# Spectral layer and 3x3 convolution on eight cores: the row transform of ky 0 to 15 moved into the multiplication

### What does this kernel compute?

```python
def _gn(v, G=32, eps=1e-5):                      # group norm, 2 channels in a group
    m = jnp.mean(g, axis=(1, 2, 4), keepdims=True); s = jnp.var(g, axis=(1, 2, 4), keepdims=True)
    return ((g - m) / jnp.sqrt(s + eps)).reshape(v.shape)
# the spectral layer: 64 x 32 modes, each with its own 64 x 64 complex matrix
u_ft = jnp.fft.rfft2(u, axes=(1, 2))
top = einsum('bxyi,ioxy->bxyo', u_ft[:, :32, :32, :], w_pos)
bot = einsum('bxyi,ioxy->bxyo', u_ft[:, h - 32:, :32, :], w_neg)
irfft2(out_ft, s=(h, w), axes=(1, 2))
# the whole
x = x + spectral(_gn(x))
x = x + conv3x3(_gn(x), kernels)
```

### Which lines change?

`om` is laid out by halves of ky, and 32 values (16 ky, real and imaginary) of four channels fill the 128 columns of one product. For ky 0 to 15 the row transform is made in eight small units in phase M, after the multiplications of ky 20 to 27, and moved by ScalarE into the partitions 0 to 31 and 64 to 95 of `th`, which is now allocated from the start. For this the weight slots become 15, and the constants `eh` are loaded earlier. For ky 16 to 31 four units are left: three in the fill, one in block 2 of the loop, whose eight moves stand in blocks 2 and 3. Each unit now takes eight moves of 32 partitions in place of four of 64. `wt` moves to PSUM, and the two conversions of the taps go from GpSimd to ScalarE and VectorE.

```diff
-SLOTS = 16
+SLOTS = 15
...
-        om = sb("om", [P, C // 2, 2, 2, NKY])
+        om = sb("om", [P, 2, C, 2, NKY // 2])
+        th = sb("th", [P, H // ROWS, ROWS // 2, C])
...
-            for n in range(NX, SLOTS):
-                if n == NX + 4:
-                    sync.wait_ge(turned, NTR + GIVEN)
+            for n in (8, 9, 10, 11, 14, 12, 13):
+                if n == 12:
+                    sync.wait_ge(hdft_done, NHG + GIVEN)
...
+    EARLY_FROM, EARLY_BANK, EG = 20, 3, 4
+    EARLY = C // QUARTERS // EG * 2
...
-            sync.dma_start(cst[:, LATE_CONST:], cst_in[:, LATE_CONST:]).then_inc(late_consts_in, 16)
+                if n == NBK * (EARLY_FROM - 4):
+                    sync.dma_start(cst[:, LATE_CONST:EH_END], cst_in[:, LATE_CONST:EH_END]).then_inc(eh_in, 16)
+            sync.dma_start(cst[:, EH_END:], cst_in[:, EH_END:]).then_inc(late_consts_in, 16)
...
+            def early_over_kx(j):
+
+                m, g = j // (EARLY // 2), j % (EARLY // 2)
+                if j == 0:
+                    pe.wait_ge(eh_in, 16)
+                    pe.wait_ge(cross_evac, 4)
+                    pe.wait_ge(squares_done, 2)
+                else:
+                    pe.wait_ge(early_taken, j)
+                for i in range(EG):
+                    last = nc.tensor.matmul(ps[:, EARLY_BANK, i * P:(i + 1) * P], om[:, 0, QUARTERS * (EG * g + i):QUARTERS * (EG * g + i + 1), :, :].rearrange("p a f y -> p (a f y)"),
+                                            con("eh")[:, m * P:(m + 1) * P], start=True, stop=True)
+                last.then_inc(early_done, 1)
+
             for n in range(NKY):
                 multiply(n)
+                if 0 <= n - EARLY_FROM < EARLY:
+                    early_over_kx(n - EARLY_FROM)
                 if group_at(n) is not None:
                     turn_modes(group_at(n))
...
+            def take_early(j):
+
+                m, g = j // (EARLY // 2), j % (EARLY // 2)
+                act.wait_ge(early_done, j + 1)
+                for a in range(QUARTERS):
+                    src = ps[32 * a:32 * a + 32, EARLY_BANK, :].rearrange("p (i m e r) -> p e m r i", i=EG, e=2, r=ROWS // 2)
+                    for e in range(2):
+                        at = QUARTERS * EG * g + a
+                        last = nc.scalar.activation(th[64 * e:64 * e + 32, 16 * m:16 * m + 16, :, at:at + QUARTERS * (EG - 1) + 1:QUARTERS], src[:, e, :, :, :], ACT.Copy)
+                last.then_inc(early_taken, 1)
+
             for n in range(NKY):
+                if 0 <= n - EARLY_FROM < EARLY:
+                    take_early(n - EARLY_FROM)
                 if group_at(n) is not None:
                     take_modes(group_at(n))
...
-    T_BANKS = (4, 6, 2, 6, 4, 6, 2, 2)
-    T_ACT = (2, 4, 5, 6, 7)
-    T_AT = {2: 6, 5: 7}
+    T_BANKS = (4, 6, 2, 2)
+    T_DVE = (2, 4, 0, 0)
+    T_AT, TAKE_AT = {2: 3}, {2: (0, 4), 3: (4, 8)}
+    PIECES = [(a, e) for a in range(QUARTERS) for e in range(2)]
...
-        wt = sb("b_wt", [P, NP, 4, C])
+        wt = ps[:, W_BANK:W_BANK + 2, :].rearrange("p b (a q o) -> p (b a) q o", a=2, q=4)
...
-        y_bank_of = lambda h: 2 if h in (1, 3) else 0
+        y_bank_of = lambda h: 2 if h == 2 else 0
...
             over_kx(0)
             over_kx(1)
-            group_sums()
+            norm_sum()
             over_kx(2)
-            over_kx(3)
-            over_kx(4)
             over_ky(0)
-            over_kx(5)
             over_ky(1)
             over_ky(2)
-            keep_running(8)
             over_ky(3)
-            keep_running(10)
+            keep_running(12)
...
             take_t(0)
-            take_t(1)
             root_sd()
+            take_t(1, 4, 6)
             root_fro()
+            take_t(1, 6, 8)
             take_t(2)
-            take_t(3)
-            take_t(4)
+            high_taps()
             high_first(0)
             high_first(1)
-            take_t(5)
+            high(1)
             for k in range(NBLK):
                 plus_minus(k)
-                if k == 0:
-                    high(1)
                 if k + 2 < NH:
                     high(k + 2)
-                if k in T_AT:
-                    take_t(T_AT[k])
+                if k in TAKE_AT:
+                    take_t(3, *TAKE_AT[k])
...
-            take_t(0)
+            take_t(0, 0, 2)
             variance()
-            take_t(1)
+            take_t(1, 0, 1)
             frobenius()
+            take_t(1, 1, 4)
             scales()
-            centre()
-            take_t(3)
             dve.wait_ge(cleared, 1)
             add_pixels(0)
+            centre()
             add_pixels(1)
+            low_taps()
             low_first(0)
             low_first(1)
```

More of the change, by code:

```diff
@@ L27 @@
 NX = 8
-SLOTS = 16
+SLOTS = 15
+ROOM_SLOTS = 8
 RUN = 8
@@ L44 @@
 LATE_CONST = CW["eh"][0]
+EH_END = CW["eh"][1]
 def constants():
@@ L70, in constants @@
     f = np.concatenate([np.cos(a) * twice, -np.sin(a) * twice], 0)
+    f = f.reshape(2, 2, NKY // 2, W).transpose(1, 0, 2, 3).reshape(2 * NKY, W)
     put("fi", np.concatenate([f, f], 0))
@@ L94 @@
 LAST_BANK = 3
+QUARTERS = 4
 class Chain:
@@ L137, in program @@
         stat = sb("stat", [P, 3])
-        late_consts_in = sem("late_consts_in")
+        late_consts_in, eh_in = sem("late_consts_in"), sem("eh_in")
         with ExitStack() as ctx_am:
-            room = ctx_am.enter_context(nc.sbuf_tensor("room", [P, SLOTS // 2 * SLOT_WORDS], F32))
-            late = ctx_am.enter_context(nc.sbuf_tensor("late", [P, SLOTS // 2 * SLOT_WORDS], F32))
+            room = ctx_am.enter_context(nc.sbuf_tensor("room", [P, ROOM_SLOTS * SLOT_WORDS], F32))
+            late = ctx_am.enter_context(nc.sbuf_tensor("late", [P, (SLOTS - ROOM_SLOTS) * SLOT_WORDS], F32))
             x_in = [sem(f"x_in{u}") for u in range(NX)]
@@ L146, in program @@
             setup(nc, x, cst_in, ker, ps, cst, con, ones, halves, taps, w_sq, xt, x_in)
-            phase_a(nc, x, w_all, ps, con, ident, ones, mean0, dev0, room, late, xt, xc, om, oc, x_in, w_in)
-            phase_m(nc, w_all, cst_in, late_consts_in, ps, cst, con, ident, ones, taps, mean0, dev0, room, late, xc, om, oc, terms, stat, w_in)
-        phase_b(nc, x_b, out, late_consts_in, ps, con, halves, taps, w_sq, dev0, om, oc, xc, terms, stat)
+            phase_a(nc, x, w_all, ps, con, ident, ones, mean0, dev0, room, late, xt, xc, om, th, oc, x_in, w_in)
+            phase_m(nc, w_all, cst_in, late_consts_in, eh_in, ps, cst, con, ident, ones, taps, mean0, dev0, room, late, xc, om, th, oc, terms, stat, w_in)
+        phase_b(nc, x_b, out, late_consts_in, ps, con, halves, taps, w_sq, dev0, om, th, oc, xc, terms, stat)
 def load_x(eng, x, xt, x_in, n):
@@ L159, in weight_slot @@
     u = n % SLOTS
-    half = (room, late)[u // (SLOTS // 2)]
-    return half[:, u % (SLOTS // 2) * SLOT_WORDS:(u % (SLOTS // 2) + 1) * SLOT_WORDS]
+    part, at = (room, u) if u < ROOM_SLOTS else (late, u - ROOM_SLOTS)
+    return part[:, at * SLOT_WORDS:(at + 1) * SLOT_WORDS]
 def setup(nc, x, cst_in, ker, ps, cst, con, ones, halves, taps, w_sq, xt, x_in):
@@ L231, in _, with phase_a @@
             nc.vector.tensor_copy(w_sq[:, :], ps[:, 2, 0:1])
-def phase_a(nc, x, w_all, ps, con, ident, ones, mean0, dev0, room, late, xt, xc, om, oc, x_in, w_in):
+def phase_a(nc, x, w_all, ps, con, ident, ones, mean0, dev0, room, late, xt, xc, om, th, oc, x_in, w_in):
     CB = 4
@@ L257, in phase_a @@
         acc = late[:, 3 * chunk:4 * chunk]
-        gw = late[:, 4 * chunk:4 * chunk + C * P].rearrange("p (c k) -> p c k", c=C)
-        gh_halves = (om[:, :, :, :, :].rearrange("p o a f y -> p (o a f y)").rearrange("p (c k) -> p c k", k=P), sb("a_gh", [P, C // 2, P]))
+        gw = th[:, :, :, :].rearrange("p h r c -> p (h r c)").rearrange("p (c k) -> p c k", c=C)
+        gh_halves = (om[:, :, :, :, :].rearrange("p h o f y -> p (h o f y)").rearrange("p (c k) -> p c k", k=P),
+                     late[:, 4 * chunk:6 * chunk].rearrange("p (c k) -> p c k", k=P))
         gh = lambda c, n: gh_halves[c // (C // 2)][:, c % (C // 2):c % (C // 2) + n, :]
@@ L520, in turned_modes, with phase_m @@
             for f in range(2) for a in range(2)]
-def phase_m(nc, w_all, cst_in, late_consts_in, ps, cst, con, ident, ones, taps, mean0, dev0, room, late, xc, om, oc, terms, stat, w_in):
+def phase_m(nc, w_all, cst_in, late_consts_in, eh_in, ps, cst, con, ident, ones, taps, mean0, dev0, room, late, xc, om, th, oc, terms, stat, w_in):
     TQ = 4
@@ L544, in phase_m @@
     PIECES = [(4 * p, 4 * p + 4) for p in range(7)] + [(28, 31), (31, 32)]
+    YH = NKY // 2
+    EARLY_FROM, EARLY_BANK, EG = 20, 3, 4
+    EARLY = C // QUARTERS // EG * 2
     CROSS_ORDER = (1, 2, 3, 0, 4, 5, 6, 7, 8)
@@ L561, in phase_m @@
         last_reduced = sem("last_reduced")
+        early_done, early_taken = sem("early_done"), sem("early_taken")
+        own = lambda n: om[:, n // YH, :, 0, n % YH]
         block = ctx.enter_context(nc.Block())
@@ L620, in cross_modes @@
```

(85 more changed lines are left out.)

### Where does the old version spend its time?

The page is one execution under the profiler, slowest core; times in us unless marked ns, Lnnn a source line. Parts: engine busy times, 40 slices in busy tenths (PEclk is TensorE's granted clock), DMA queues, the critical chain, the costliest instruction groups (busy, mean ns, idle before and its releaser), DMA issues. The chain is left out here.

```text
span 498.3 us, 5977 instructions; the slowest of 8 cores (494.5 to 498.3 us)
## 1 busy us (share of the span) xinstructions
PE 401.5 (81%) x2270; PEld 176.3 (35%) x2270; DVE 405.9 (81%) x500; ACT 177.2 (36%) x195; POOL 228.5 (46%) x110
## 2 busy tenths in 40 slices
PE   1786698446545667668889979999999999999995
PEld 1221364111201211011229735554444544445442
DVE  3677683699999786667676579999999999999995
ACT  0676521100100020002005565775555555555561
POOL 0066500000000000000000899999999999999960
PEclk9989998697979575566999999999999999999999
DMA  8999999999999999999946334445555545552232
GB/s 235 335 339 339 350 340 344 333 329 346 331 345 341 339 345 337 334 339 336 329 167 187 119 119 137 145 145 168 169 162 163 166 165 161 163 160 86 84 120 103
DMA packets 23196, 119.04 MB, mean 239 GB/s; under 512 B 2112, under 2 KB 2368, under 8 KB 10880
## 3 DMA queue, kind: packets, MB, share of 16 engines
q1 hardware_dynamic: 23168, 118.66, 71.8%
HBM read 101.74 MB, written 16.91 MB: 238 GB/s over the span
## 5 line engine op out<-in xcount | busy, mean ns | idle before, releaser
L1283 POOL TENSOR_TENSOR b_vb<-b_yb 128x1024 f32<-128x1024 f32 x31 | 109.9, 3545 | 0.0
L1289 POOL CAST b_wh<-b_wt 128x1024 f16<-128x1024 f32 x1 | 1.0, 1037 | 214.3 <-DVE b_wt L1184 214.3
L1212 DVE SCALAR_TENSOR_TENSOR b_zl<-b_vb,b_sc,b_zh 128x2048 f16<-128x2048 f32 x31 | 84.1, 2713 | 3.1 <-ACT b_zh L1083 3.1
L1005 PE MATMUL ps<-b_zh,b_wh 128*128 128x512 f16 (+2 forms) x288 | 77.1, 356 | 4.0 <-DVE b_zl L1212 1.7
L1005 PE MATMUL ps<-b_zl,b_wh 128*128 128x512 f16 (+2 forms) x288 | 76.8, 355 | 0.0
L1005 PE MATMUL ps<-b_zh,b_wl 128*128 128x512 f16 (+2 forms) x288 | 76.7, 355 | 0.0
L1099 ACT ACTIVATE b_pm<-ps,stat,b_sc 128x512 f32<-128x512 f32 (+1 forms) x66 | 47.1, 763 | 78.8 <-DVE b_ob L1233 66.5
L595 PE MATMUL ps<-room,cst 128*32 128x512 f32 x256 | 43.8, 792 | 38.4 <-DVE cst L715 23.8
L1083 ACT ACTIVATE b_zh<-b_vb,b_sc 128x2048 f16<-128x2048 f32 x31 | 61.9, 1998 | 14.5 <-POOL b_vb L1285 14.5
L723 DVE TENSOR_TENSOR m_picked<-ps,cst 128x512 f32<-128x512 f32 x62 | 41.9, 699 | 27.1 <-PE ps L595 26.2
L726 DVE TENSOR_REDUCE om<-m_picked 128x64 f32<-128x1024 f32 x31 | 59.7, 1925 | 1.1
(11 more groups left out here) (156 smaller groups left out, 415.6 us busy)
## 6 DMA issues: line engine op xcount, KB each, us to landing
room<-w_all SPq DMA_DIRECT2D x32, 1024.0 KB, 13.0
late<-w_all SPq DMA_DIRECT2D x32, 1024.0 KB, 12.7
room<-x SPq DMA_DIRECT2D x16, 1024.0 KB, 18.7
b_xt<-x_b SPq DMA_DIRECT2D x16, 1024.0 KB, 7.0
out<-b_ob SPq DMA_DIRECT2D x32, 512.0 KB, 3.1
cst<-constants SPq DMA_DIRECT2D x1, 552.5 KB, 4.2
cst<-constants SPq DMA_DIRECT2D x1, 357.5 KB, 11.7
kw<-kernels SPq DMA_DIRECT2D x1, 144.0 KB, 5.3
```

Of the source, the lines that this page charges most:

```text
L1005: last = nc.tensor.matmul(ps[:, CV + i, at * PH:(at + len(pairs)) * PH], w[:, part, 2 * side:2 * side + 2, :].rearrange("p q o -> p (q o)" ...
L1212: v.scalar_tensor_tensor(z_slot(zl, h), v_slot(h), col["rstd"], z_slot(zh, h), ALU.mult, ALU.subtract).then_inc(z_lo, 1)
L1283: nc.gpsimd.tensor_tensor(vb[:, h % VB, :, 0:2, :], cols[:, :, :, 0:PH], cols[:, :, :, 1:1 + PH], ALU.subtract)
```

### What were the times without the change?

| | |
|---|---|
| time, median of 2 runs | 501.15 us (500.01 to 502.29) |
| the profiled execution's time / its span | 500.04 us / 498.3 us |
| TensorE busy | 401.5 us (81%) |
| VectorE busy | 405.9 us (81%) |
| ScalarE busy | 177.2 us (36%) |
| GpSimd busy | 228.5 us (46%) |
| DMA, mean over the span | 239 GB/s, 119.04 MB |
| chain that ended last, TensorE's share | 42% |

### Faster or slower?

The kernel now needs 1.3% more time.

| | before | changed |
|---|---|---|
| time, median | 501.05 us (10 runs) | 507.29 us (11 runs) |
| ratio to before, 95% interval | | 1.0127 (1.0094 to 1.0159) |
| profiled execution: time / span | 500.04 / 498.3 us | 506.75 / 505.0 us |
| spans of the eight cores | 494.5 to 498.3 us | 501.8 to 505.0 us |
| TensorE, VectorE busy | 401.5, 405.9 us | 403.8, 416.6 us |

The change made the kernel slower by about 6 us. One of the 11 executions of the changed kernel took 545.64 us, with the four cores of one die at a granted clock of about 0.80; the ratio is taken without it. The first view is busy time by stretch in the changed kernel (PE, PEld, DVE, ACT, POOL, then the granted clock, the DMA share and GB/s); its first and last lines answer to the earlier trace rows. The middle one lies in the fill; the fourth line is the same stretch of the kernel before.

The account below looks back on a forecast made before the run. The weight stream was taken to set the pace up to 265 us, moves the fill, and a busy TensorE the loop. Constants +0.4, fill -3.3, loop -2.0 gave -4.9 us: 496.3 us, range 492.5 to 500.0.

Parts of the forecast that it names:

- The early units fit into idle time: Up to 265 us: eight early units, about 8 us of TensorE and 25 us of ScalarE, fit into idle time.
- the constants loaded earlier: Ahead of the last weights: 0.13 MB of constants cost about 0.4 us at the weight stream's rate.
- The rival that the prediction named: Multiplication held up by fewer slots and ScalarE's long moves; weight stream halts three slices, about 505 us; no separate chance.
- Ten moves and two roots, 6.4 us, then the first over_ky at 273.3 us: Fill: ScalarE's moves and roots end 3.7 us earlier; allowing 0.4 us for taps, the first product comes 3.3 us earlier.
- One unit less in the loop, 2.0 us: Loop: of two units of 1.98 us on the chain, one goes, saving 2.0 us.
- VectorE may keep some of it: Loop: VectorE, nearly full at 136.21 of 140 us, may keep part of the 2.0 us saved; no size given.

### Why was the prediction wrong?

**The main cause.** The change made every move from PSUM into `th` slow, because its elements now lie 16 bytes apart: four channels share one product, so each quarter of the partitions holds every fourth channel. A move took 1.05 us on ScalarE and 1.04 on VectorE instead of 0.59 and 0.69. With neighbouring elements and everything else as in the changed kernel, the moves took 0.59 and 0.68 us and the kernel 496.86 us instead of 507.29. With the same gap put into the kernel before, the moves took 1.07 and 1.05 us and that kernel 507.13 us instead of 500.75. The other difference of the moves, 32 partitions instead of 64, made no difference that these rows show.

**The early units fit into idle time: right.** The prediction put the eight early units at nothing and the constants loaded earlier at 0.4 us. On the slowest cores phase B begins at 263.92 us in the changed kernel and at 263.90 before, with the DMA share unchanged at 0.95; on the mean of the eight cores it begins 0.6 us later (262.75 and 262.12), but the cores differ by more than that. The early moves took 38 us of ScalarE where the prediction had 25, because of the same gap (0.60 us each, 0.38 with neighbouring elements), and the idle time held that too. The rival that the prediction named, a halt of the weight stream with a time of 505 us, came near the measured time, but not by its mechanism: the weights streamed as before.

**Ten moves and two roots, 6.4 us, then the first over_ky at 273.3 us: the step that failed.** The count was right and the price was wrong. The prediction took 0.6 and 0.7 us from the moves before, which write eight neighbouring elements, though the new index writes every fourth one. The ten moves and two roots took 11 us, and `over_ky` began at 278.17 us, 1.1 us later than before instead of 3.7 earlier. The same price returned twice behind it. The third unit's eight moves hold ScalarE until 286.40 us, ahead of the taps, and the first product comes at 293.78 us, 5.4 us later than before instead of 3.3 earlier. And TensorE, idle 5 us while it waited, came back at a granted clock of 0.50 and took 2.08 us for what takes 1.13. With neighbouring elements the first `over_ky` was 3.4 us and the first product also 3.4 us ahead of the kernel before, counted from the start of phase B; the rest of the step was sound.

**One unit less in the loop, 2.0 us: right in itself, then lost.** From block 5 to block 6, where the kernel before has its second unit, the changed kernel gains 1.7 us, and with neighbouring elements 1.9 us. But its own four moves in each of blocks 2 and 3 take 4.3 us a block and put ScalarE on the chain: 2.2 us lost from block 1 to block 5. With neighbouring elements these blocks lose nothing.

**VectorE may keep some of it: right in kind, without a number.** VectorE fills the loop in the changed kernel, 6.446 us a block against 6.357, which costs 1.9 us from block 6 to block 27. The slower pace goes with one order of GpSimd's three instructions against VectorE's split, and the slow moves in blocks 2 and 3 set it: ahead of them the splits lay 6.38 us apart in the same kernel, and with their unit left out a block took 6.376 us. With neighbouring elements VectorE took 6.376 us too, and TensorE went from block 6 to block 27 in 133.5 us, as before.

From the start of phase B, the changed kernel's 6.7 us in the profile are thus: 3.4 when block 1 begins, 2.2 in the two blocks with moves, -1.7 for the unit saved, 1.9 by the pace, and the last 0.9 behind the last `over_ky`.

The change as it was meant gains: with neighbouring elements 496.86 us against 500.75, which is 3.9 us of the 4.9 predicted for the change as it is. In its profile the fill gave 3.4 us and the unit saved 1.9, and 0.7 were lost behind the last `over_ky`. That run leaves the channels of the spectral result in another order, so it is the price of the gap, not a finished kernel.

### What carries over to other kernels?

A price taken from a row holds for its access pattern as well as for its shape: before a move is costed by partitions and elements, compare the innermost step of what it writes. Splitting a unit by partitions can turn a neighbouring index into a strided one, and that can cost more than the whole change gains. In a loop that fills two engines which delay each other, one or two interrupted blocks can set the pace of all later ones, so read the time of a late block, not only the block that was changed.

### What did the runs show of the hardware?

A float32 copy from PSUM into SBUF cost about the same with the written elements side by side (0.59 us for 512 a partition on ScalarE, 0.69 on VectorE) and 8 bytes apart (0.61 and 0.70), and more with 16 bytes between them: 1.07 and 1.05 us with 64 partitions, 1.05 and 1.04 with 32. At 16 bytes the two engines, which differ otherwise, cost nearly the same. The Trainium skill, SBUF - State Buffer, states in section "Door 1: The DMA port swizzle" that SBUF has lines of 16 bytes, that two hits in a line are needed for the full rate, and that each step to a new line costs; these moves agree: two elements in 16 bytes go at nearly the full rate, one at 0.55 of it on ScalarE and 0.66 on VectorE.

GpSimd's instruction that meets VectorE's split of two SBUF inputs grows by 2.05 us (1.28 to 3.33, 1.89 to 3.94), and the split grows from 2.34 to 3.01 us by what GpSimd has already begun. The Trainium skill, SBUF - State Buffer, "Who interferes with whom", says that a VectorE instruction with two SBUF inputs contends with a GpSimd one that reads SBUF, and that whoever issues first blocks the other; the traces agree in both directions. The block's pace went with which of GpSimd's instructions is caught: 6.446 us for the second in two kernels, 6.376 for the third in one.
